# An attention and mixture-of-experts layer: shifts by row groups, another block order, places on GpSimd

### Which function is being tuned?

```python
def reference(...):                      # x: 4 sequences x 1024 tokens x 256
    x = x + attn(layernorm(x))           # 16 heads of 16, causal, window of 64 keys
    x = x + ffn(layernorm(x))

# attn: q, k, v = y Wq', y Wk', y Wv'
#       softmax(q k' / 4 + bias) v, then Wo'
# ffn:  logits = z gate_w' + lb_bias ; top 2 of 8 experts by sigmoid(logits)
#       wmean[e] = mean of the normalised weights of the tokens that chose e
#       out = sum over e of where(chosen, mlp_e(z) * wmean[e], 0) + mlp_shared(z)
#       mlp(z) = (silu(z G') * (z U')) D'    experts 128 wide, shared 256 wide
```

### Which lines change?

The negated maxima are split into two bf16 parts. Each part gets a DMA of its own, and the parts lie in two groups of 64 rows, so that the shift's two matmuls contract over 64 rows each. On TensorE the shift of a block comes right behind the scores of the next block. The logits of a group go from block 0 to block 3, the transposes of z from block 3 to block 0 of the group after, and the places one group later. VectorE reduces the maxima ahead of its other work of the block, and its split of the expert weights is done in two halves. The seven operations that turn counts into places leave VectorE for GpSimd, where sums over the eight experts become three additions. ScalarE puts the exponential first in each block. The rest of the diff adapts the start and the end of the sweep and the counts of the semaphores.

```diff
         rmax = sb("rmax", [P, 2, P])
         negm = sb("negm", [32, 2, 32])
-        negs = sb("negs", [2 * 32, 2, 32], F32R)
+        negs = sb("negs", [2 * 32, 2, 32], BF16)
         pvs = sb("pvs", [P, 2 * KT * WIN])
...
                 def load_mrow(b, pb):
-                    eng.wait_ge(s_nl, b + 1)
-                    eng.dma_start(f(mrow[0:P:32, pb, :]).rearrange("m (a c) -> m a c", c=32),
-                                  f(negs[:, pb, :])).then_inc(s_mr[pb], 16)
+                    for part, ready in enumerate((s_nh, s_nl)):
+                        eng.wait_ge(ready, b + 1)
+                        eng.dma_start(shift[32 * part:P:64, pb, :].rearrange("m (a c) -> m a c", c=32),
+                                      negs[32 * part:32 * part + 32, pb, :]).then_inc(s_mr[pb], 16)
...
+                def places(G, c):
+
+                    eng.wait_ge(s_rk, 8 * (G + 1))
+                    eng.tensor_tensor(picked[:, K, :, :], chosen[:, G % 2, 0, :, :],
+                                      const("expert").unsqueeze(1).to_broadcast([P, TPG, E]), ALU.mult).then_inc(s_pl, 1)
+                    eng.wait_ge(s_sl, G + 1)
+                    eng.tensor_tensor(picked[:, 0:K, :, :], slots[:, :, :].unsqueeze(1).to_broadcast([P, K, TPG, E]),
+                                      chosen[:, G % 2, :, :, :], ALU.mult).then_inc(s_pl, 1)
+                    eng.tensor_tensor(seen[:, :], seen[:, :], sel[:, TPG * G, :], ALU.add).then_inc(s_pl, 1)
+                    eng.wait_ge(s_pl, 8 * G + 3)
+                    eng.tensor_tensor(seen[:, :], seen[:, :], sel[:, TPG * G + 1, :], ALU.add).then_inc(s_pl, 1)
+                    for n, w in ((5, 4), (6, 2), (7, 1)):
+                        eng.tensor_tensor(picked[:, :, :, 0:w], picked[:, :, :, 0:w], picked[:, :, :, w:2 * w],
+                                          ALU.add).then_inc(s_pl, 1)
+                        eng.wait_ge(s_pl, 8 * G + n)
+                    eng.tensor_copy(slot[:, c, :, :], picked[:, 0:K, :, 0]).then_inc(s_ix, 1)
+                    eng.tensor_copy(z[:, c, :, D + 1], picked[:, K, :, 0]).then_inc(s_pl, 1)
+
                 def scatter(G, c):
 
+                    places(G, c)
+                    eng.wait_ge(s_pl, 8 * (G + 1))
...
                 def step(g, turn, place, par, old, ahead):
-                    if not isinstance(g, int) or g + 3 < NG:
-                        rstd_of(0, g + 4)
-                    if old == 3:
-                        if turn:
-                            eng.wait_ge(s_sc[place], 64 * turn)
-                        scatter(g - 3, (place + 1) % GPB)
+                    if g and g + 2 < NG:
+                        rstd_of(0, g + 3)
+                    if g >= GPB:
+                        scatter(g - GPB, place)
                     if old:
+                        if g > GPB:
+                            eng.wait_ge(s_sc[(g - 1) % GPB], 64 * ((g - 1) // GPB))
                         rstd_of(1, g)
 
                 def prologue():
                     rstd_of(0, 3)
 
                 def epilogue():
+                    scatter(NG - 4, 0)
+                    eng.wait_ge(s_sc[(NG - 1) % GPB], 64 * ((NG - 1) // GPB))
+                    rstd_of(1, NG)
                     scatter(NG - 3, 1)
-                    rstd_of(1, NG)
                     scatter(NG - 2, 2)
                     scatter(NG - 1, 3)
...
                 def shift_of(b, g, n):
-                    eng.wait_ge(s_mr[n % 2], 16 * (2 * g + n // 2 + 1))
+                    eng.wait_ge(s_mr[n % 2], 32 * (2 * g + n // 2 + 1))
                     for c in range(2):
-                        mm = eng.matmul(S[n % 2][:, c, :], ones2[:, c, :], mrow[:, n % 2, :],
+                        mm = eng.matmul(S[n % 2][:, c, :], onesb[64 * c:64 * c + 64, :], shift[64 * c:64 * c + 64, n % 2, :],
                                         start=False, stop=True, skip_group_check=True)
                     mm.then_inc(s_M, 1)
...
-                        after(eng, s_lg, G)
+                        after(eng, s_zTl, G)
...
+                    after(eng, s_lg, G)
                     transposes(z[:, c], BANK_B, s_zTp)
...
-                    eng.wait_ge(s_rk, 10 * G + 8)
+                    eng.wait_ge(s_rk, 8 * (G + 1))
+                    after(eng, s_ix, G)
...
+                        shift_of(b, g, n)
                         if n == 1:
                             eng.wait_ge(s_v, g + 1)
                         if old or n:
                             pv_of(b - 1, 1 - par if n == 0 else par, (n - 1) % BPG, old or n > 1)
-                        if ahead and n < 3:
-                            (q_of, k_of, v_of)[n](g + 1, (0,))
+                        project = (q_of, k_of, v_of)[n] if ahead and n < BPG - 1 else None
+                        if project:
+                            project(g + 1, (0,), (0,))
+                        if n == 1 and not ahead:
+                            logits_of(g - 2)
+                        if old == 3 and n == (3 if ahead else 2):
+                            places_of(g - 3)
+                        if ahead or n < BPG - 1:
+                            if n == 0 and old == 3:
+                                eng.wait_ge(s_sl, g - 3)
+                            maxima_T(b + 1, n2)
+                        if project:
+                            project(g + 1, (0,), (1,))
+                        if n == 3 and ahead and old >= 2:
+                            eng.wait_ge(s_x2, TPG * g)
+                            logits_of(g - 2, (0,))
+                        if old or n:
+                            pvT_of(b - 1)
+                        if n == 3 and ahead and old >= 2:
+                            logits_of(g - 2, (1,))
                         if n == 3 and ahead == 2:
                             eng.wait_ge(s_v, g + 2)
                             yT_of(g + 2)
-                        if old or n:
-                            pvT_of(b - 1)
-                        if n == 1 and old == 3:
-                            eng.wait_ge(s_sl, 5 * (g - 3) + 1)
-                        if ahead or n < BPG - 1:
-                            maxima_T(b + 1, n2)
-                        shift_of(b, g, n)
+                        if project:
+                            project(g + 1, (1,))
+                        if n == 1 and not ahead:
+                            eng.wait_ge(s_lg, g - 1)
                         if n in (1, 2) and old:
                             wo_of(g - 1, (n - 1,))
-                        if ahead and n < 3:
-                            (q_of, k_of, v_of)[n](g + 1, (1,))
+                        if n == 0 and old >= 2:
+                            zT_of(g - 2, (place - 2) % GPB)
                         if old or n:
                             oT_of(b - 1)
-                        if n == 0 and old >= 2:
-                            logits_of(g - 2)
-                        if n == 0 and old == 3:
-                            eng.wait_ge(s_nm, b + 2)
-                            places_of(g - 3)
-                        if n == 3 and old:
+                        if n == 3 and not ahead:
                             zT_of(g - 1, (place - 1) % GPB)
 
...
+                        exp_of(b, n, old == 0)
+                        if old or n:
+                            pv_copy(b - 1)
+                        if n == 0 and ahead:
+                            q_copy(g + 1)
                         if n == 0 and old >= 2:
                             zT_hi(g - 2, old >= 3)
-                        if old or n:
-                            pv_copy(b - 1)
                         if n == 1 and ahead:
-
-                            eng.wait_ge(s_k, g + 1)
-                            eng.copy(kT[:, 1 - par, :, 0, :], kT[:, par, :, BPG, :]).then_inc(s_halo, 1)
-                            q_by_heads(g + 1, 1 - par, (2,))
+                            q_by_heads(g + 1, 1 - par, (1, 2))
+                            k_copy(g + 1, 1 - par)
+                        if n == 2 and ahead:
+                            v_copy(g + 1, 1 - par, (0,))
+                        if n == 3 and 2 <= g < NW + 2:
+                            w = g - 2
+                            eng.wait_ge(s_wf[w % 2], 16 * (w // 2 + 1))
+                            eng.copy(wF[0][:, weights_at(w), :], wraw_of[:, w % 2, :]).then_inc(s_wFh, 1)
                         if n == 3 and ahead == 2:
                             hi_of(yT[:, 0, :, :], BANK_A, s_yTp, s_yTh, g + 2)
-                        exp_of(b, n, old == 0)
-                        if n == 0 and ahead:
-                            q_copy(g + 1)
-                        if n == 1 and ahead:
-                            k_copy(g + 1, 1 - par)
                         if old or n:
                             if n in (1, 3) and old:
                                 eng.wait_ge(s_wo, TPG * (g - 1) + (n + 1) // 2)
                             oT_hi(b - 1, (n - 1) % BPG)
```

(179 more changed lines are left out.)

14 lines of the change are left out of this document (6 added, 8 removed).

### Where does the old version spend its time?

How to read it: one execution, slowest core, us unless ns; L and a number is a source line. 1 busy time by engine, 2 the same in 40 slices (tenths; PEclk the granted TensorE clock), 3 DMA queues, 4 the chain that set the end, 5 groups by cost and what they waited for, 6 DMA issues and landing times.

```text
span 577.4 us, 16574 instructions
## 1 busy us (share of the span) xinstructions
PE 522.3 (90%) x5633; PEld 441.9 (77%) x5633; DVE 460.7 (80%) x1590; ACT 331.5 (57%) x768; POOL 192.0 (33%) x244
## 2 busy tenths in 40 slices
PE   7789999999999999999999977877899999999886
PEld 6567777777877876777777756867799899898786
DVE  6667888889899899889887884877777777775897
ACT  4457666576566675665666633242477777775222
POOL 5101013313313313312311320530266656664771
PEclk9899999999999999999999997989899999999899
DMA  8500102212312213211211223455665555553994
GB/s 257 184 3 5 39 4 76 92 43 76 102 32 81 99 32 103 76 36 72 76 44 38 75 77 110 156 177 153 220 166 156 163 151 161 166 152 122 396 399 138
DMA packets 42480, 67.97 MB, mean 118 GB/s; under 512 B 9756, under 2 KB 28575, under 8 KB 42400
## 3 DMA queue, kind: packets, MB, share of 16 engines
q1 hardware_dynamic: 33856, 42.72, 24.0%
q0 software_dynamic: 6528, 16.86, 8.0%
q10 hardware_dynamic: 2016, 7.34, 4.0%
HBM read 35.75 MB, written 31.66 MB: 117 GB/s over the span
## 4 chain that ended last, share of the span: by engine, by line
PE 54%; DVE 28%; ACT 6%; DMA 5%; issue 5%; POOL 1%; DVEq 0%; POOLq 0%; SPq 0%; ACTq 0%
PE ps L487 28%; DVE rmax L1070 8%; PE ps L546 5%; PE ps L561 4%; DMA y_rows<-vm,dest 3%; PE ps L574 3%; PE ps L556 2%; PE ps L610 2%; DMA kT<-z_slots 2%; PE ps L541 2%; PE ps L774 2%; DVE xs L1262 2%; DVE wF L1106 1%; ACT probs L876 1%; DVE yT L1045 1%
## 5 line engine op out<-in xcount | busy, mean ns | idle before, releaser
L487 PE MATMUL ps<-wF,wA 128*128 x648 | 107.0, 304 | 4.0 <-DVE wA L1387 3.0
L876 ACT ACTIVATE probs<-ps 128x1024 f32<-128x1024 f32 x64 | 65.6, 1025 | 70.2 <-PE ps L561 70.2
L443 POOL DMA_INDIRECT z_slots<-z,slot x64 | 63.4, 991 | 106.0 <-DVE slot L1167 91.4
L487 PEld LDWEIGHTS ps<-wF,wA 128*128 128x128 f32 x648 | 87.1, 190 | 10.3 <-issue 9.6
L1070 DVE TRANSPOSE_TENSOR_REDUCE rmax<-ps 128x32 f32<-128x1024 f32 x64 | 79.8, 1247 | 18.3 <-PE ps L546 17.0
L472 POOL DMA_INDIRECT y_rows<-vm,dest x72 | 70.0, 972 | 72.8 <-ACT vm L1022 46.1
L546 PE MATMUL ps<-bd,kT 64*128 64x256 f32 x512 | 66.6, 380 | 0.0
L404 POOL TENSOR_TENSOR rstd<-mv,epsb 128x2 f32<-128x2 f32 x32 | 6.5, 203 | 176.1 <-DVE mv L1055 176.0
L487 PE MATMUL ps<-yT,wA 128*128 128x256 f32 x384 | 58.8, 290 | 2.4 <-DVE yT L1045 2.4
L487 PEld LDWEIGHTS ps<-yT,wA 128*128 128x128 f32 x384 | 50.6, 189 | 7.2 <-issue 1.9
L546 PEld LDWEIGHTS ps<-bd,kT 64*128 64x128 f32 x512 | 50.0, 191 | 5.0
(11 more groups left out here) (179 smaller groups left out, 1197.3 us busy)
## 6 DMA issues: line engine op xcount, KB each, us to landing
kT<-z_slots SPq DMA_DIRECT2D x72, 129.0 KB, 2.3
zT_scratch<-zT SPq DMA_DIRECT2D x16, 512.0 KB, 3.0
bd<-y_rows SPq DMA_DIRECT2D x8, 512.0 KB, 9.0
out<-xs SPq DMA_DIRECT2D x16, 256.0 KB, 4.6
wraw_of<-wffn SPq DMA_DIRECT2D x10, 384.0 KB, 3.3
xs<-x SPq DMA_DIRECT2D x7, 512.0 KB, 6.2
wA<-zT_scratch ACTq DMA_DIRECT2D x7, 512.0 KB, 4.1
yT<-zT_scratch ACTq DMA_DIRECT2D x4, 512.0 KB, 4.4
```

The lines of the kernel that those rows point to most:

```text
L443: eng.indirect_dma_start(z_slots, bass.IndirectOffsetOnAxis(ap=slot[:, c, j, t:t + 1], axis=0), z[:, c, t, :], None, bounds_check=E * REGI ...
L487: mm = eng.matmul(out, lhsT(a), rhs(b), start=start and n == 0, stop=stop and n == 2, skip_group_check=skip)
L876: eng.activation(probs[:, n % 2, :], S[n % 2].rearrange("p a c -> p (a c)"), ACT.Exp, scale=HD ** -0.5).then_inc(s_P, 1)
```

### How long did it take before?

| | |
|---|---|
| median of three runs | 576.4 us (576.02 to 577.87) |
| the profiled execution | 579.21 us, span 577.4 us |
| TensorE busy | 522.3 us, 90% of the span |
| VectorE busy | 460.7 us, 80% |
| ScalarE busy | 331.5 us, 57% |
| GpSimd busy | 192.0 us, 33% |
| chain that ended last | TensorE 54%, VectorE 28%, ScalarE 6%, DMA 5%, issue 5% |

### What was predicted before the run?

Block price, about 5.2 us, set mostly by TensorE's queue, VectorE close behind. About 1 us a group over some 15 groups saves 13 to 16 us, reordering perhaps 2, the end costs 2: 562 us, between 551 and 574.

### Faster or slower?

New time over old: 1.0955, so slower.

The median is 633.3 us (628.3 to 638.1, ten runs) against 577.8 us (576.0 to 578.7, ten runs) of the kernel before: a ratio of 1.0955, interval 1.0922 to 1.0987. The change makes the kernel 9.6% slower. The forecast was 562 us.

The account below looks back on a forecast made before the run.

Parts of the forecast that it names:

- The shift's early place would still leave the DMA time enough: Sweep: shift moved ahead of the block's rest; nearly a block stays between maxima and shift (4 us before), so DMA fits.
- Half the shift's time would come off TensorE, 0.22 us a block: Sweep, TensorE: two half-height matmuls side by side halve the shift's 0.47 us, saving 0.22 us a block, 0.9 a group.
- VectorE's seven operations, 1.2 us a group, would shorten the group: Sweep: places operations leaving VectorE free about 1.2 us a group; with TensorE's similar relief the group shrinks about 1 us.
- the 2 us that the new order of the maxima, logits and transposes was to take out of the waiting: Sweep: maxima first, logits and transposes moved, should remove a little remaining waiting, perhaps 2 us in all.
- The end of the sweep would cost 2 us: After the sweep: the chain from the last logits to the table gets longer, charged at 2 us.
- The rival named in the prediction: Maxima's two DMAs land late, TensorE stalls 0.4 us in 64 blocks, GpSimd's end chain costs 6 us: about 590 us; slower 9%.

### Why was the prediction wrong?

The main cause of the slowdown is a DMA held up behind another one's wait in SyncE's order. The change splits VectorE's division of an expert's weights in two, with the second half in the next group's first block. The load of further weights needs the buffer that this half reads; in SyncE's list it stands ahead of the DMAs that bring the block's maxima; and the change also moves the shift, which needs those maxima, to the front of TensorE's block. So in eight of the sixteen groups TensorE waits about 5 us: in one of them the rounded part of the maxima was ready at 186.77 us, their DMA was issued at 190.41 and the shift began at 193.98. The group grows from 21.0 to 27.2 us, 49.5 us over eight groups. With the weights load alone moved one block later on SyncE the changed kernel took 588.2 us instead of 633.3; with the split alone made in one operation again it took 586.4 us. So 45 to 47 of the 56 us lost hang on this one order; the forecast of 562 us had nothing for it.

Point by point:

- **The shift's early place would still leave the DMA time enough.** This step failed, in two ways. The prediction took the 4 us between the maxima and the shift in the kernel before, and expected the new order to keep nearly a block, some 5 us, between them. The new order shortens the distance: from the ready maxima to the shift it was 3.7 to 3.9 us and is 2.0 to 3.1 us in blocks with no load in the way. In the shortest that is no more than the DMA takes: the shift waits for it 0.22 to 0.25 us there, and nothing is left to absorb a delay. And the time that counts begins when the queue gets to the DMA: the prediction did not go through the list of the engine that issues it, nor see that the wait of the load had moved a block later with the second half. The Trainium skill, in "DMA: Bandwidth & Descriptors", section "Anatomy of one DMA — SWDGE (gpsimd) path", states for a DMA that GpSimd issues that any semaphore wait is spent on the issuing sequencer before dispatch. The trace agrees for SyncE: it issued nothing until 0.03 us after the half was done, then the load and the maxima within 0.38 us.
- **The place and the halves work together.** With the halves put alone into the kernel before, SyncE held the ready maxima up by 2.24 us in the same way, but TensorE, whose shift stands late in the block there, waited only 1.3 us in each of eight groups, and the time was 590.1 us. The whole change but for the halves, with the shift early and the split in one operation, took 586.4 us. Against 577.5 us before (in the runs beside these), each side alone costs 9 to 13 us, and together they cost 56 us.
- **Half the shift's time would come off TensorE, 0.22 us a block.** This term was wrong as well. With the two bf16 parts alone in the kernel before, all orders kept, the time was 579.9 us, 0.2 to 0.9% above before. Between full-height instructions the half-height pair loses the overlap of weight loads on both sides, and from the maxima to the next products it took 1.46 us against 1.40. In the "TensorEngine Tiling (Array Packing)" page of the Trainium skill, section "Key Properties", changing the tiling mode is said to drain TensorE. The trace fits that, with the product's first weights loaded 0.23 us ahead of its start before and not ahead at all here; no run shows that it is a drain. In the changed kernel the shift follows the scores, which are half-height too, and takes 0.22 us of the chain against 0.47 before; that part of the idea works.
- **VectorE's seven operations, 1.2 us a group, would shorten the group.** They did leave VectorE, whose busy time fell from 460.7 to 446.4 us. The group did not follow. With the hold-up removed by moving the load, the eight groups still took 21.7 us, against 21.0 before; and in the changed kernel itself the four groups after them, which have no load, took 21.6 us each against 20.6. TensorE's wait ahead of transposing the maxima, between 100 and 290 us, is 10.7 us there and 2.6 us in the kernel before: TensorE arrives at a result that VectorE has not delivered yet, and VectorE, with the maxima ahead of its other work, waits 11.2 us for TensorE's transposed maxima, a wait that the kernel before does not show. So the 2 us that the new order of the maxima, logits and transposes was to take out of the waiting did not come either. Which of the moves within VectorE's order is to blame was not separated, and the 9 to 11 us that remain without the hold-up are not fully accounted for.
- **The end of the sweep would cost 2 us.** It is the right sign and somewhat more: from the last store of z within the sweep to the first fill of empty tiles it takes 44.9 us, against 41.4. GpSimd now runs each group's small operations and its scatter one after the other there, and has 6.9 us of the chain between 395 and 440 us; in the kernel before it has none between 341 and 383 us.
- **The rival named in the prediction,** late DMAs with 0.4 us in each of 64 blocks, had the right place and the wrong form: 5 us in eight blocks, and about 0.2 us in a third of the others. It had the DMAs late by themselves, and did not have the hold-up ahead of them.

### What carries over to other kernels?

When an operation is moved later, look up every engine that waits for it, queues of DMAs too, and read what stands behind that wait in the same list: a small transfer on the critical path inherits the wait of whatever was placed ahead of it. Moving a consumer forward takes away the slack that hid such delays, so the two kinds of move should be looked at together. And here a pair of half-height matmuls saved nothing between full-height neighbours (579.9 us against 577.5), while behind half-height ones it took 0.22 us of the chain instead of 0.47; count the loads on either side, not the matmul's own time.

### What was not expected of the hardware?

The stall has a second cost, in the granted clock. Five-microsecond stretches of the changed kernel around the one at 189 us:

```profile
184.00:189.00 5.00, 4.42 (x62) 3.67 (x62) 4.41 (x14) 2.80 (x6) 3.50 (x12) 1.00 0.03 9
189.00:194.00 5.00, 0.13 (x4) 0.02 (x2) 2.16 (x4) 0.40 (x1) 2.60 (x3) 0.72 0.64 179
194.00:199.00 5.00, 5.00 (x53) 4.40 (x54) 1.70 (x8) 2.89 (x5) 0.00 (x0) 0.60 0.01 0
199.00:204.00 5.00, 4.75 (x66) 3.77 (x65) 3.62 (x12) 2.72 (x7) 0.00 (x0) 1.00 0.28 108
```

TensorE was busy for 0.13 us of the stalled stretch; the granted clock fell there, and in the next one it is 0.60 on average, which between its two levels means mostly 1.2 GHz; in the stretch after that it is back at 1.00. The 32 products of probabilities and values behind the stalled shift took 1.08 us, against 0.65 us in the block before. By the maxima's starts, the block with the stall is 11.1 us and the same kernel's others are 5.2 to 5.5; 4.87 us of the difference is the wait of the shift's matmul, so an estimate of 0.7 to 1.0 us is left for the slower clock and whatever else the stall set back.
